# Last cross attention in units of one head group by two key tiles, with shift rows laid by TensorE and ScalarE

**Trace summary.** How to read it: one execution, slowest core, us unless ns; L and a number is a source line. 1 busy time by engine, 2 the same in 40 slices (tenths; PEclk the granted TensorE clock), 3 DMA queues, 4 the chain that set the end, 5 groups by cost and what they waited for, 6 DMA issues and landing times. The chain is left out here.

```text
span 491.2 us, 9132 instructions; the slowest of 8 cores (487.0 to 491.2 us)
## 1 busy us (share of the span) xinstructions
PE 450.1 (92%) x3106; PEld 303.8 (62%) x3106; DVE 327.0 (67%) x748; ACT 244.6 (50%) x478; POOL 153.7 (31%) x277
## 2 busy tenths in 40 slices
PE   9699977999999969987578999999999999997996
PEld 8366664899999869976455544443434343335885
DVE  5678927999899527725589677777778787303432
ACT  4799830444433526625491354566556445562221
POOL 1074500877777331312086441111111111111000
PEclk9989999999999998989779999999999999998899
DMA  7850012333000039543500505003610410000800
GB/s 134 289 152 4 0 45 72 113 114 108 28 1 1 1 59 294 110 113 80 118 17 1 118 11 118 2 2 65 147 34 1 104 25 3 1 1 10 249 1 9
DMA packets 21240, 33.86 MB, mean 69 GB/s; under 512 B 5417, under 2 KB 13150, under 8 KB 21194
## 3 DMA queue, kind: packets, MB, share of 16 engines
q1 hardware_dynamic: 20794, 32.44, 25.4%
q0 software_dynamic: 400, 0.84, 0.8%
HBM read 20.50 MB, written 0.11 MB: 42 GB/s over the span
## 5 line engine op out<-in xcount | busy, mean ns | idle before, releaser
L1977 ACT ACTIVATE cross_p<-cross_s_ps 125x896 f32<-125x896 f32 x96 | 88.1, 917 | 87.6 <-PE cross_s_ps L1896 87.6
L2031 DVE TENSOR_TENSOR cross_top<-cross_a_ps,cross_top 125x448 f32<-125x448 f32 x158 | 91.1, 618 | 31.4 <-PE cross_a_ps L1852 30.9
L1509 POOL TENSOR_TENSOR cross_ring<-cross_ring,cross_shift 125x224 f32<-125x224 f32 x87 | 63.8, 768 | 29.2 <-ACT cross_shift L1483 18.5
L1999 POOL COPY cross_v<-all_v 125x64 f32<-125x64 f32 x96 | 22.7, 237 | 140.2 <-PE cross_o_ps L1915 140.2
L1451 PE MATMUL cross_o_ps<-cross_ctx_n,cross_ring 125*112 125x129 f32 x384 | 57.1, 276 | 0.7 <-ACT cross_ring L1494 0.7
L1915 PE MATMUL cross_o_ps<-cross_p,cross_v 125*20 125x224 f32 x768 | 55.2, 360 | 0.7 <-ACT cross_p L1977 0.7
L1451 PEld LDWEIGHTS cross_o_ps<-cross_ctx_n,cross_ring 125*112 125x112 f32 x384 | 52.2, 176 | 3.7 <-ACT cross_ring L1494 1.4
L1896 PE MATMUL cross_s_ps<-cross_s_x,all_k_both 128*128 128x448 bf16 x192 | 53.0, 358 | 0.0
L1416 PE MATMUL cross_s_ps<-cross_q,context_ctx_t 128*125 128x224 f32 x192 | 51.5, 358 | 1.5 <-PEq L31 1.5
L1896 PE MATMUL cross_s_ps<-cross_s_y,keys_k_y 128*128 128x448 bf16 x192 | 52.0, 352 | 0.0
L1852 PE MATMUL cross_a_ps<-cross_s_y,keys_k_y 128*128 128x448 bf16 x174 | 48.4, 355 | 2.3 <-DVE cross_s_y L2014 1.9
(11 more groups left out here) (346 smaller groups left out, 764.9 us busy)
## 6 DMA issues: line engine op xcount, KB each, us to landing
experts_w<-in_L_ffn_W SPq DMA_DIRECT2D x8, 512.0 KB, 9.3
cross_ctx_n<-in_ctx_n SPq DMA_DIRECT2D x4, 750.0 KB
all_k_both<-keys_k_hi SPq DMA_DIRECT2D x32, 93.8 KB
all_k_both<-keys_k_mid SPq DMA_DIRECT2D x32, 93.8 KB
cross_mask<-in_mask SPq DMA_DIRECT2D x4, 656.2 KB
keys_k_y<-all_hidden SPq DMA_DIRECT2D x4, 656.2 KB
context_ctx_t<-in_ctx_t SPq DMA_DIRECT2D x3, 750.0 KB, 10.0
experts_gu<-in_L_ffn_gate_up_w SPq DMA_DIRECT2D x4, 512.0 KB
```

The lines of the kernel that those rows point to most:

```text
L1509: nc.gpsimd.tensor_tensor(ring[:, m % RING, :], ring[:, m % RING, :], shift[m // KT % 2][:, :], ALU.add).then_inc(shifted_p, 1)
L1977: nc.scalar.activation(p[m % NP][:, :, :], s_ps[0:KP, GU * (m % 2):GU * (m % 2) + GU, 0:GQ], ACT.Exp)\
L1999: nc.gpsimd.tensor_copy(v_1[:, m % NV, :, 0:DH], keys.v[:, n // 2, t, first:first + HU * DH] .rearrange("p (h c) -> p h c", h=HU)).then_in ...
L2031: nc.vector.tensor_tensor(top[n % 2][:, k, :], bank, top[n % 2][:, k, :], ALU.max)\
```

**Timings so far.**

| what | value |
|---|---|
| time, median of 3 runs | 493.58 us (493.18 to 494.93) |
| the profiled execution's own time | 492.9 us |
| span of its slowest core | 491.2 us (cores 487.0 to 491.2) |
| PE busy | 450.1 us (92%) |
| DVE busy | 327.0 us (67%) |
| ACT busy | 244.6 us (50%) |
| POOL busy | 153.7 us (31%) |
| PE busy from 280 to 440 us of the span | 160.0 of 160.0 us |
| PE busy from 240 to 280 us | 29.25 of 40.0 us, granted clock 0.87 |

**Task.**

```python
x = x + _L1_xattn_ref(_layernorm(x), ctx_1024, ctx_1024, Wqkv, bqkv, Wo, bo, mask_BxS2, mask_SxS2, 32)

def _L1_xattn_ref(q, k, v, ...):      # 56 queries, 1500 keys, 32 heads of 4 numbers
    proj = concat([q, k, v]) @ Wqkv + bqkv
    ...
    scores = einsum('bhqd,bhkd->bhqk', qp, kp) / sqrt(dh)
    scores = where(mask, NEG, scores)
    y = einsum('bhqk,bkhd->bqhd', softmax(scores), vp)
    return y @ Wo + bo
```

**Modification.** The three blocks become one. A step is one head group by two key tiles, so there are 16 units of 6 steps, still 96 steps; pass A runs 9 steps ahead. The query bias enters as a matmul of one row, and the live mask multiplies the normed input ahead of its scaling; the first batch row's `s_y` is put together by whole rows on ACT, DVE and POOL. The shift is split while it still lies by queries, a small matmul for each of 4 quarters lays it as 3 rows in PSUM, and ACT copies them into `s_y`, where they now are rows 0 to 2; the three DMAs of each unit go. DVE divides each unit's finished `sums` in place, and 4 instead of 2 output matmuls add them up. In GpSimd's program the splitting of the remaining keys is at other steps. The diff, cut:

```diff
-    GU, NU = G // 2, 2 * B
-    HU, HT = GU * HG, GU * HG // 4
-    NP, NV = 6, 6
-
-    HA = HG // 4
+    ST, NU = KT // 2, G * B
+    HT = HG // 2
+    NP, NV = 4, 6
...
+        sums = r.sb("sums", [128, NU, S])
+        dens = q_rest[:, :, :].rearrange("p g (b s) -> p (g b) s", s=S)
+        a_ps, s_ps = r.ps("a", [128, 2, 512]), r.ps("s", [128, 4, 512])
...
-        LEAD = KT + 6
-        STEPS = range(-LEAD, NU * KT + 6)
-        SPLITS = {0: (0, 6), 1: (6, 10), 2: (10, 12), **{m: (2 * m + 4, 2 * m + 6) for m in range(4, 10)}}
...
+        q_ps = (s_ps[:, 0, :], s_ps[:, 1, :], o_ps[:, :], den_ps[:, :])
+        mean_ps, var_ps, live_ps, spare = s_ps[:, 2, :], s_ps[:, 3, :], a_ps[:, 0, :], a_ps[:, 1, :]
...
+        LEAD = ST + 3
+        END = NU * ST
+        STEPS = range(-LEAD, END + 4)
+        SPLITS = {5: (0, 20), 8: (20, 24)}
...
+        def laying(i):
+            return unit_at(i, ST - LEAD + 1)
...
-                def shift_to_rows(n):
-
-                    sp.wait_ge(row_split, 4 * n + 4)
-                    b, first = n // 2, GU * (n % 2)
-                    for k in range(3):
-                        sp.dma_start(s_y[b % 3][S + k:S + k + 1, first:first + GU, :, :], row[k][:, :])\
-                            .then_inc(shift_in[n], 16)
...
+                norm.tensor(pe, n_norm, x, mean_ps, var_ps, spare, lambda: keys.spread_live(pe, live_ps))
+                pe.wait_ge(ready, 2)
+                for g in range(G):
+                    nc.tensor.matmul(q_ps[g][:, 0:NTOK], bias_q[:, g, :], keys.live_row[:, :], start=True, stop=False)
+                pe.wait_ge(norm.ready, n_norm + 1)
+                for g in range(G):
+                    nc.tensor.matmul(q_ps[g][:, 0:NTOK], w_rep[:, g, :, :].rearrange("p k c -> p (k c)"),
+                                     xn[:, :], start=False, stop=True).then_inc(q_ready, 1)
...
                 def pass_a(m):
-                    n, t = divmod(m, KT)
-                    b = n // 2
-                    if t == 0 and n % 2 == 0:
-                        pe.wait_ge(prep_first, HG - HA)
-                        pe.wait_ge(prep_y, HG * b + HA)
+                    n, t = divmod(m, ST)
+                    b, g = divmod(n, G)
+                    if t == 0:
+                        if n == 0:
+                            pe.wait_ge(first_rows, 1)
+                        elif b == 0:
+                            pe.wait_ge(other_rows, g)
+                        else:
+                            pe.wait_ge(prep_y, HG * b)
                         pe.wait_ge(k_y_in[b], KY_IN)
-                    for k in range(GU):
+                    for k in range(2):
 
                         if m >= LEAD + 1:
-                            pe.wait_ge(maxed, GU * (m - 1) + k + 1)
+                            pe.wait_ge(maxed, 2 * (m - 1) + k + 1)
                         elif m >= 2:
-                            pe.wait_ge(maxed, GU * (m - 2 + (m == LEAD and LEAD % 2 == 1)) + k + 1)
-                        g = GU * (n % 2) + k
-                        nc.tensor.matmul(a_banks(m)[:, k, 0:GQ], k_y[b % 3][:, g, KP * t:KP * t + KL],
+                            pe.wait_ge(maxed, 2 * (m - 2 + (m == LEAD and LEAD % 2 == 1)) + k + 1)
+                        at = KP * (2 * t + k)
+                        nc.tensor.matmul(a_banks(m)[:, k, 0:GQ], k_y[b % 3][:, g, at:at + KL],
                                          s_y[b % 3][:, g, :, :].rearrange("p h s -> p (h s)"),
                                          start=True, stop=True).then_inc(a_ready, 1)
 
...
+                def lay_row(n):
+
+                    if n == 0:
+                        pe.wait_ge(ones_set, 3)
+                    pe.wait_ge(row_split, 4 * n + 4)
+                    for q in range(4):
+                        mm = nc.tensor.matmul(den_ps[0:3, HP * q:HP * q + HP], row[:, q, :], turner[:, :],
+                                              start=True, stop=True)
+                    mm.then_inc(row_ready, 1)
...
                 for i in STEPS:
-                    if 0 <= i < NU * KT:
+                    if 0 <= i < END:
                         pass_b(i)
-                    if i + LEAD < NU * KT:
+                    if i + LEAD < END:
                         pass_a(i + LEAD)
                     if i < 0:
-                        norm.keep_clock(o_ps, 2)
-                    for k in range(GU):
-                        if turning(i, 1 + k) is not None:
-                            turn(turning(i, 1 + k), k)
-                    if turning(i, 1 + GU) is not None:
-                        turn_back(turning(i, 1 + GU))
-                    if 1 <= i <= NU * KT:
+                        if i == 1 - LEAD:
+                            pe.wait_ge(q_left, 1)
+                        if i > -LEAD:
+                            norm.keep_clock(s_ps[:, 0, :], 2)
+                    if turning(i) is not None:
+                        turn(turning(i))
+                    if laying(i) is not None:
+                        lay_row(laying(i))
+                    if i == -1:
+                        bias_of_values()
+                    if 1 <= i <= END:
                         product(i - 1)
-                    if ended(i, 3) is not None:
-                        denominators(ended(i, 3))
+                    if dividing(i) is not None:
+                        denominators(dividing(i))
                 norm.keep_clock(s_ps[:, 0, :], 5)
+                pe.wait_ge(u_done, NU)
+                for g in range(G):
+                    mm = nc.tensor.matmul(a_ps[:, 0, 0:NTOK], wo[:, g, :],
+                                          sums[:, :, :].rearrange("p (b g) s -> p g b s", g=G)[:, g, :, :],
+                                          start=(g == 0), stop=(g == G - 1))
+                mm.then_inc(final, 1)
...
+                def copy_row(n):
+
+                    act.wait_ge(row_ready, n + 1)
+                    b, g = divmod(n, G)
+                    nc.scalar.activation(s_y[b % 3][0:3, g, :, :], den_ps[0:3, 0:GQ].rearrange("p (h s) -> p h s", s=S),
+                                         ACT.Copy).then_inc(shift_laid, 1)
+
+                act.wait_ge(q_ends, 4)
+                act.wait_ge(q_low, 2)
+                act.wait_ge(q_put, 2)
                 for h in range(HG):
                     prepare_x(0, h)
-                for h in range(HG):
-                    prepare_y(1, h)
-                for h in range(HG):
-                    prepare_x(1, h)
-                for h in range(HG):
-                    prepare_y(2, h)
-                for m in range(NU * KT):
+                copy_row(0)
+                act.wait_ge(bias_ready, 1)
+                nc.scalar.activation(shift_o[:, :], o_ps[:, 0:1], ACT.Identity, bias=bo[:, 0:1]).then_inc(biased, 1)
+                for m in range(END):
...
+                    if laying(m) is not None:
+                        copy_row(laying(m))
+
+                    b, h = divmod(m, G * ST)
+                    if b == 0 and h < HG:
+                        prepare_y(1, h)
+                    elif b == 0 and h < 2 * HG:
+                        prepare_x(1, h - HG)
+                    elif b == 0:
+                        prepare_y(2, h - 2 * HG)
...
+                def other(g):
+
+                    pool.wait_ge(q_high, g + 1)
+                    nc.gpsimd.tensor_tensor(s_y[0][64:128, g, :, :],
+                                            q_1[64:128, g, 0:S].unsqueeze(1).broadcast_to([64, HG, S]),
+                                            keys.own_y[64:128, :].unsqueeze(2).broadcast_to([64, HG, S]), ALU.mult)\
+                        .then_inc(other_rows, 1)
+
+                other(1)
+                pool.wait_ge(q_high, G)
+                pool.wait_ge(other_rows, 1)
+                nc.gpsimd.tensor_copy(q_x[64:96, :, :], q_1[64:96, :, :]).then_inc(q_put, 1)
+                pool.wait_ge(q_put, 1)
+                for n, (a, b) in enumerate(HALVES):
+                    pool.wait_ge(q_mid, n + 1)
+                    nc.gpsimd.tensor_tensor(q_x[32:64, a:b, :], q_rest[32:64, a:b, :], q_2[32:64, a:b, :],
+                                            ALU.subtract).then_inc(q_low, 1)
+                pool.wait_ge(q_low, 2)
+                nc.gpsimd.tensor_copy(q_y[64:128, :, :], q_1[64:128, :, :]).then_inc(q_put, 1)
+                other(2)
+                other(3)
+                pool.wait_ge(other_rows, G - 1)
+
+                for m in range(END):
...
                     for k in range(*SPLITS.get(m, (0, 0))):
                         keys.alone(pool, keys.ALONE + k // 4, k % 4)
-                    if m == 3:
-                        keys.hide_alone(pool, 2)
-                    elif m == 9:
+                    if m == 8:
                         pool.wait_ge(keys.k_alone, 4 * (B * NKC - keys.ALONE))
                         laid.end_x(pool, 1)
+                        keys.hide_alone(pool, 2)
+                    elif m == 11:
```

(183 more changed lines are left out.)

236 lines of the change are left out of this document (98 added, 138 removed).

**Estimate beforehand.** TensorE waits in the attention's prologue and is fed all the time in the steps, so added work counts fully: 493.6 - 20 + 11 + 10 + 4 + 0.5 (output projection) = 499, put at 497.5 us, within 488 to 503.

**Effect.** The kernel now needs 2.9% more time.

The kernel after takes 508.06 us (median of 4 runs, 506.93 to 508.61) against 493.39 us for the kernel before, run beside it: a ratio of 1.0287, 95% interval 1.026 to 1.0315. It is 14.7 us slower. The profiled execution has a span of 505.2 us against 491.2.

The account below looks back on a forecast made before the run.

Parts of the forecast that it names:

- The sign and the mechanism of the stalls: TensorE's program order: slower, chance 0.54; it reaches the laying before VectorE's small operations end, stalling 0.4 to 0.9 us a unit.
- 11 us of TensorE work: Nine pass A steps no longer hidden, eight more clears and denominators, sixteen shift-laying groups instead of eight turnings back: 11 us.
- 10 us of stalls: At the laying, TensorE waits for VectorE's reduction and four dependent small operations: about 10 us in all.
- 4 us for GpSimd: Twenty splits take 18.5 us from about 251, step 6 wants values near 267; with mask work about 4 us.
- the gain ahead of pass B: In the attention prologue: pass B's second operand begins at about 253 instead of 273.06, 20 us earlier.
- absorbed stalls: Allowance on the sum: each stall may be partly absorbed, so 499 was put at 497.5 us.
- pass A 8.7 us earlier: Attention prologue: without the block boundary and with one operand to lay, pass A begins at 241 instead of 249.67.
- the nine prologue steps: Pass A's lead of 9 instead of 18 steps, each held by about 1.1 us of maxima.
- The other side: If VectorE's small operations end before TensorE arrives and GpSimd keeps ahead, 14 us of stalls vanish: about 485 us.
- my own theory behind it: Theory V, for the follow-ups: VectorE sets the steps' pace; the later laying alone would save 3 to 6 us.

**Why the kernel became slower, and where the prediction was right or wrong.**

The main cause is that VectorE's maxima became one chain of dependent operations, on an engine that at the same time got twice as many divides, folds and splits (16 instead of 8 of each; the reductions over keys stay at 16), while TensorE waits for it in program order. Before, the two maxima of a step belonged to two head groups and two tiles, and a step of two took 1.07 us in the prologue; after, two key tiles of one head group go into the same tile, each waits for the one before, and a step takes 1.46 us. With two tiles again, and nothing else changed (the merge of the two is left out), the kernel took 498.2 instead of 508.1 us, ten of the 14.7 us that were lost. The merge would be an estimated 0.6 us more of VectorE a unit, by the 0.62 us of one maximum, and no run measured what it costs the kernel. The other way round, the kernel before with only a wait added that chains the two maxima of a step took 498.5 us, 5 more. With the laying and the denominators also moved and the divides of 14 of 16 units left out, the kernel with two tiles took 487.6 us, 1.2% less than the kernel before, though TensorE still did all that the change had added for it. So TensorE's own added work, some 8 us, is less than what the prologue gained, and does not by itself make the time longer.

Point by point:

- *The sign and the mechanism of the stalls.* The prediction held slower for the likeliest, by stalls of TensorE at the laying (the small matmuls that put the shift down as rows), because VectorE's maxima, reduction and small operations end after TensorE has come to it. That is what happened: TensorE's wait at the laying is 8.9 us over the steps. The forecast had the reduction begin 1.46 us after that step's pass A and the small operations end at 2.9 to 3.4 us; in the step looked at they are at 2.09 and 3.58 us, since a divide and a chained maximum stand ahead. A second wait, that of the turning (TensorE's transposes of the maxima) for the divide, was not forecast (3.8 us). The two, with the matmuls' own hand-over, are 1.0 us of each period: 12.51 us measured against the 11.52 that the same matmuls take in the run without the 14 divides and with two maximum tiles.
- *The cost in the steps.* The prediction added 11 us of TensorE work, 10 us of stalls and 4 us for GpSimd, 25 in all; the stretch grew by 27.2 us. Of its parts, TensorE's own came to 0.33 us a period (11.52 against 11.19), 4.6 us, and 3.4 us for nine steps of pass A at 0.38, so 8 rather than 11; the stalls came to 14 rather than 10 (0.99 in each of 14 periods); the direct stall of 4 us for GpSimd didn't come, because TensorE was itself later: the values of step 6 lay ready at 269.56, and their product came at 278.81. About 2 us went to the first two steps at half clock, 1.3 us to a longer second laying, and 2 us of the stretch are not accounted for.
- *The step that failed: the gain ahead of pass B.* The prediction put it at 20 us; it is 11.4. These 8.6 us are most of the 10.6 by which the forecast missed; 2.2 more came in the steps, 1.6 that it had taken off for absorbed stalls were not absorbed, and stages outside the attention gave 2.2 back. It put pass A 8.7 us earlier, and relative to the norm it is 6.2 us earlier, since the norm's filling matmuls, the bias matmuls and the query matmuls stand behind one another at a granted clock of 0.69: the normed input was ready at 238.2 us, and the query matmuls began at 240.9. It put the nine prologue steps at 1.1 us each, the spacing of maxima in the trace of before. It read a duration off independent operations and used it for dependent ones: they took 1.46 us, 3 us more in all. The run with two maximum tiles had 4.5 us less in the prologue, of which these 3 are the chain's and the rest came with a shorter idle time ahead of the first laying (1.88 instead of 2.77 us).
- *What else held the prologue.* GpSimd split key chunks at the same time, and VectorE's four tiny operations took 2.3 us (254.38 to 256.64) instead of 0.8. TensorE idled 2.77 us, and then ran at half its clock (1.2 of 2.4 GHz), a granted 0.50 from 257.2 to 261.09 and 0.51 from there to 266.07. With the splitting moved behind the first product those operations took 0.17 to 0.18 us each, the idle time was 1.29 us, matmuls of 448 columns came 0.19 instead of 0.37 us apart, and pass B began 3.5 us earlier, counted from pass A; the moved work then held a product for 5.9 us, and the kernel took 513.7 us.
- *The other side.* The best case of 485 us supposed that VectorE's operations end before TensorE wants them. The run without the 14 divides comes near this case, 487.6 us, but by leaving work out. So the gain ahead of pass B is real, 11.4 us, and it was more than given back in the steps; that the whole work can be done in such a time is not shown.
- *What fell of my own theory behind it.* I expected that laying a step later would turn stalls into slack. Alone it made the kernel 509.5 us: the period rose to 12.94 us, because TensorE then waited at the clear of the accumulator, a matmul by zeros ahead of a unit's first product (9.4 us) and in pass A (5.9 us) for the same VectorE. With two tiles as well it took 496.8 us and a period of 12.12 us, 0.5 us of which is the divide ahead of the products' mask; two tiles without the later laying had the same 12.12 us. So order matters; how much of what is left is order and how much is load was not separated, and I showed no order that removes every wait with the divides in place.

The Trainium skill bears on GpSimd's part. "SBUF — State Buffer", section "Who interferes with whom", has VectorE and GpSimd share a port pair under an exclusive lock: copies and casts in a two-port mode, and operations with two inputs in SBUF beside a GpSimd operation that reads SBUF, block until the one that holds the lock ends. By that rule the small operations should end with GpSimd's, and this case's trace agrees: VectorE's last split, of two SBUF inputs, ran from 255.60 to 256.64 beside a GpSimd operation from 255.48 to 256.61, and took 0.17 us where GpSimd was idle.

**What to carry to other kernels.**

When a unit of work is cut another way, ask which operations were independent by the old cut and became a chain by the new one, and take for a chained operation its own spacing, not that of neighbours that overlap: 0.72 against 0.54 us here. When units become smaller, what is done once a unit is done more often, here 16 divides, folds and splits instead of 8; write VectorE's period beside TensorE's, step by step, before handing the work of a transfer to the engines. And a wait that vanishes from one place of an in-order engine must be looked for at its next places before it is called removed.

**What the hardware did that was not expected.**

- A VectorE operation of 125x448 that waits for the one before it starts 0.72 us after it (345.05 to 345.77), one that does not wait 0.54 us (343.65 to 344.19), with a duration of 0.62 us in either case. "VectorE: DVE Perf Modes" of the Trainium skill, section "The DRAIN you can't avoid", says that a semaphore after each operation costs nothing extra; where the next operation waits on it, this case measures about 0.18 us each. It is the wait and not the shared tile that costs this: in the kernel before with such a wait added, the two maxima of a step have two tiles, and the second starts 0.71 us after the first (255.44 to 256.15) instead of 0.54 (253.04 to 253.58).
- Four operations on 112x4 elements took 0.8 us alone and 2.3 us beside GpSimd's 128x500 operations. In the run without the 14 divides one cast of 112x4 took 2.37 us, until 277.27, beside a GpSimd operation that ended at 277.22.
- TensorE's clock was granted at 0.50 to 0.51 from 257.2 to 266.07, behind an idle time of 2.77 us that ended at 256.79 and lay among small matmuls. With two maximum tiles the idle time at this place was 1.88 us, until 252.54, and the clock was granted at 0.50 from 254.6 to 256.8. With 1.29 us, in the run with the later splitting, it stayed at 1.00 and the matmuls of 448 columns kept their 0.19 us distance.
